# Second attention and the norms with fewer steps, chunk 0 first and chunks 2 and 3 beside the first spline jobs

### What is the reference?

```python
# t: tokens x 128
u = ln(t)                                    # (t - mean) / sqrt(var + 1e-5) over the 128 channels
q = u @ Wq + bq; k = u @ Wk + bk; v = u @ Wv + bv
att = softmax(q @ k.T, axis=-1)              # 256 x 256 for each image
col = att.sum(axis=1); scale = col / (1e-9 + col)
y = batch_norm((scale[..., None] * v) @ Wo + bo)
t = t + relu(y) + u
# spline network: u2 = ln(t); h = kan(u2); t = t + kan(h)
def kan_layer(x, grid, w_base, w_spline):
    bases = b_splines(x, grid, 3)            # 8 cubic splines for each feature
    return silu(x) @ w_base.T + einsum('nig,oig->no', bases, w_spline)   # 128 -> 512, then 512 -> 128
```

### What was edited?

- **Norm.** TensorE multiplies with a centring matrix (identity minus 1/128) and gives x minus mean at once, in place of a mean matmul and a VectorE subtraction. ScalarE squares it from PSUM, and a copy (`ln_keep`, VectorE; ScalarE for chunks 1 to 3 of the second norm) brings it to SBUF. The factor is spread over the partitions by four 128-column matmuls of a broadcast column with the identity, in place of a GpSimd product and a 512-column matmul with ones; `key_scales` goes the same way. GpSimd keeps the residual additions alone.
- **Order.** Chunk 0 goes through the attention and the second norm by itself before job 0. Chunk 1's exponentials and what follows stand between the steps of job 0; chunks 2 and 3 are spread over jobs 1 to 5 (`BESIDE`). Every chunk has its own buffers and two PSUM banks; the value matmul comes after the exponentials, as its bank held scores.
- **Tables.** ScalarE's tables are switched by hand at more places (`exp_table`, `sqrt_table`).
- **TensorE.** The first hidden tile takes its base slot last in its first block, and the remaining attention matmuls of chunks 2 and 3 stand within the first and second hidden tiles.

Jobs up to the ring's turn are unrolled on VectorE in the new order. The branch for uneven knots (`general_tiles`), which does not run with these inputs, is changed to match; it and the changed declarations are left out here.

```diff
-        k1, v1, sv, yr = ([take(CH) for u in range(2)] for j in range(4))
-        e1 = [take(2 * BC, N) for u in range(2)]
-        dg1 = [take(CH) for u in range(2)]
-        q1 = [take(CH) for u in range(2)]
+        q1, k1, v1, e1 = [], [], [], []
+        for c in range(NC):
+            if c == NC - 1:
+                sq = take(T)
+                used[0] = 3 * NBAS * CH + RING * SLOTS * CH + MT * CH
+            q1.append(take(CH))
+            k1.append(take(CH))
+            v1.append(take(CH))
+            e1.append(take(2 * BC, N))
         used[0] = 0
         ring = take(RING, SLOTS, CH)
...
-            return 3 * (c % 2) + j
+        LN1_BANKS = ((1, 2), (4, 5), (0, 3), (6, 7))
+        L1_BANKS = ((1, 2), (4, 5), (6, 7), (4, 5))
+        def ln_bank(j, c, i):
+            return ps[:, (LN1_BANKS, L1_BANKS)[j][c][i if j == 0 else 1 - i], :]
+        def l1_bank(c, i):
+            return ps[:, L1_BANKS[c][i], :]
...
-            nc.tensor.matmul(ps[:, LN_BANKS[j][c][0], :], mean_w[:, :], chunk(src, c), start=True, stop=True)\
-                .then_inc(s_ln[j]["mean_ps"], 1)
         def ln_centre(eng, j, c, src):
-            eng.wait_ge(s_ln[j]["mean_ps"], c + 1)
-            nc.vector.tensor_tensor(chunk(xc, c), chunk(src, c), ps[:, LN_BANKS[j][c][0], :], ALU.subtract)\
-                .then_inc(s_ln[j]["centred"], 1)
+            nc.tensor.matmul(ln_bank(j, c, 0), centre_w[:, :], chunk(src, c), start=True, stop=True)\
+                .then_inc(s_ln[j]["centred_ps"], 1)
+        def ln_keep(eng, j, c):
+            eng.wait_ge(s_ln[j]["squared"], c + 1)
+            if j == 1 and c > 0:
+                ins = nc.scalar.activation(chunk(xn, c), ln_bank(j, c, 0), ACT.Copy)
+            else:
+                ins = nc.vector.tensor_copy(chunk(xn, c), ln_bank(j, c, 0))
+            ins.then_inc(s_ln[j]["kept"], 1)
+        def ln_sq(j, c):
+            if j == 0:
+                return chunk(sq, c)
+            return k1[c] if c < 2 else chunk(xn, c - 2)
         def ln_square(eng, j, c):
-            eng.wait_ge(s_ln[j]["centred"], c + 1)
-            nc.scalar.activation(chunk(sq, c), chunk(xc, c), ACT.Square).then_inc(s_ln[j]["squared"], 1)
+            eng.wait_ge(s_ln[j]["centred_ps"], c + 1)
+            nc.scalar.activation(ln_sq(j, c), ln_bank(j, c, 0), ACT.Square).then_inc(s_ln[j]["squared"], 1)
         def ln_var(eng, j, c):
             eng.wait_ge(s_ln[j]["squared"], c + 1)
-            at = LN_BANKS[j][c][2]
             for m in range(CH // P):
-                ins = nc.tensor.matmul(ps[:, LN_BANKS[j][c][1], at + m:at + m + 1], chunk(sq, c)[:, m * P:(m + 1) * P], mean_w[:, 0:1],
+                ins = nc.tensor.matmul(ln_bank(j, c, 1)[:, m:m + 1], ln_sq(j, c)[:, m * P:(m + 1) * P], mean_w[:, 0:1],
                                        start=True, stop=True)
             ins.then_inc(s_ln[j]["var_ps"], 1)
-        def ln_sd(eng, j, c, n=1):
-            eng.wait_ge(s_ln[j]["var_ps"], c + n)
-            nc.scalar.activation(devs(c, n), ps[:, LN_BANKS[j][c][1], 0:n * (CH // P)], ACT.Sqrt, bias=eps[:, 0:1])\
-                .then_inc(s_ln[j]["sd"], n)
-        def ln_inv(eng, j, c, n=1):
-            eng.wait_ge(s_ln[j]["sd"], c + n)
-            nc.vector.reciprocal(devs(c, n), devs(c, n)).then_inc(s_ln[j]["inv"], n)
-        def ln_diag(eng, j, c):
+        def ln_sd(eng, j, c):
+            eng.wait_ge(s_ln[j]["var_ps"], c + 1)
+            nc.scalar.activation(devs(c), ln_bank(j, c, 1)[:, 0:CH // P], ACT.Sqrt, bias=eps[:, 0:1])\
+                .then_inc(s_ln[j]["sd"], 1)
+        def ln_inv(eng, j, c):
+            eng.wait_ge(s_ln[j]["sd"], c + 1)
+            nc.vector.reciprocal(devs(c), devs(c)).then_inc(s_ln[j]["inv"], 1)
+        def on_rows(out, columns):
+            for m in range(CH // P):
+                ins = nc.tensor.matmul(out[:, m * P:(m + 1) * P], columns[:, m:m + 1].to_broadcast([P, P]), ident,
+                                       start=True, stop=True)
+            return ins
+        def ln_bcast(eng, j, c):
             eng.wait_ge(s_ln[j]["inv"], c + 1)
-            nc.gpsimd.tensor_tensor(chunk(sq, c).rearrange("p (b n) -> p b n", n=P),
-                                    ident.unsqueeze(1).to_broadcast([P, CH // P, P]),
-                                    devs(c).unsqueeze(2).to_broadcast([P, CH // P, P]), ALU.mult).then_inc(s_ln[j]["diag"], 1)
-        def ln_bcast(eng, j, c):
-            eng.wait_ge(s_ln[j]["diag"], c + 1)
-            nc.tensor.matmul(ps[:, LN_BANKS[j][c][3], :], ones[:, :], chunk(sq, c), start=True, stop=True)\
-                .then_inc(s_ln[j]["bcast_ps"], 1)
+            on_rows(ln_bank(j, c, 1), devs(c)).then_inc(s_ln[j]["bcast_ps"], 1)
         def ln_scale(eng, j, c):
+            eng.wait_ge(s_ln[j]["kept"], c + 1)
             eng.wait_ge(s_ln[j]["bcast_ps"], c + 1)
-            nc.vector.tensor_tensor(chunk(xn, c), chunk(xc, c), ps[:, LN_BANKS[j][c][3], :], ALU.mult)\
+            nc.vector.tensor_tensor(chunk(xn, c), chunk(xn, c), ln_bank(j, c, 1), ALU.mult)\
                 .then_inc(s_ln[j]["done"], 1)
...
+            nc.gpsimd.tensor_scalar(centre_w[:, :], ident, -1.0 / P, None, ALU.add).then_inc(s_cw, 1)
...
-            def residual(c):
+            for c in range(NC):
                 pool.wait_ge(s_ln[0]["done"], c + 1)
                 nc.gpsimd.tensor_tensor(chunk(t2, c), chunk(x, c), chunk(xn, c), ALU.add).then_inc(s_zx, 1)
-            def scale_diag(c):
-                pool.wait_ge(s_scl, c + 1)
-                nc.gpsimd.tensor_tensor(dg1[c % 2].rearrange("p (b n) -> p b n", n=P),
-                                        ident.unsqueeze(1).to_broadcast([P, 2 * BC, P]),
-                                        col[:, 2, c % 2, :].unsqueeze(2).to_broadcast([P, 2 * BC, P]), ALU.mult).then_inc(s_dg, 1)
-            for c in range(NC):
-                ln_diag(pool, 0, c)
-            residual(0)
-            residual(1)
-            scale_diag(0)
-            scale_diag(1)
-            residual(2)
...
             def relu_out(c):
                 act.wait_ge(s_sv, c + 1)
-                if c >= 2:
-                    act.wait_ge(s_t2, c - 1)
-                nc.scalar.activation(yr[c % 2], sv[c % 2], ACT.Relu, bias=bn[:, 3:4], scale=bn[:, 2:3]).then_inc(s_yr, 1)
-            for c in range(NC):
-                ln_square(act, 0, c)
-                if c >= 1:
-                    ln_sd(act, 0, c - 1)
+                nc.scalar.activation(v1[c], v1[c], ACT.Relu, bias=bn[:, 3:4], scale=bn[:, 2:3]).then_inc(s_yr, 1)
+            def exp_table():
+                nc.scalar.activation(touch[:, 0:1], eps[:, :], ACT.Exp)
+            def sqrt_table():
+                nc.scalar.activation(touch[:, 1:2], eps[:, :], ACT.Sqrt)
+            def chunk_1_exps():
+                exp_table()
+                exps(1)
+            def chunk_1_deviation():
+                sqrt_table()
+                ln_sd(act, 1, 1)
+            def squares_of(c):
+                ln_square(act, 1, c)
+                ln_keep(act, 1, c)
+            def deviations():
+                ln_sd(act, 1, 2)
+                ln_sd(act, 1, 3)
+            ln_square(act, 0, 0)
+            ln_square(act, 0, 1)
+            ln_sd(act, 0, 0)
+            ln_square(act, 0, 2)
             qk_out(0)
-            ln_sd(act, 0, NC - 1)
-            nc.scalar.activation(touch[:, 0:1], eps[:, :], ACT.Exp)
+            ln_sd(act, 0, 1)
+            exp_table()
+            exps(0)
             output_out(0)
+            ln_square(act, 0, 3)
+            sqrt_table()
+            ln_sd(act, 0, 2)
+            relu_out(0)
             qk_out(1)
-            output_out(1)
-            exps(0)
-            exps(1)
-            relu_out(0)
-            relu_out(1)
-            qk_out(2)
-            output_out(2)
+            ln_sd(act, 0, 3)
             ln_square(act, 1, 0)
-            qk_out(3)
-            output_out(3)
-            ln_square(act, 1, 1)
-            exps(2)
-            exps(3)
-            nc.scalar.activation(touch[:, 1:2], eps[:, :], ACT.Sqrt)
-            ln_sd(act, 1, 0, 2)
-            def last_squares():
-                ln_square(act, 1, 2)
-                ln_square(act, 1, 3)
-            def last_deviation(c):
-                ln_sd(act, 1, c)
-            def last_relus():
-                relu_out(2)
-                relu_out(3)
-            beside_first = {1: (last_relus,),
-                            NG - 1: (last_squares, lambda: last_deviation(2), lambda: last_deviation(3))}
+            ln_sd(act, 1, 0)
+            BESIDE = {0: {0: (chunk_1_exps,), 1: (lambda: output_out(1),), 2: (lambda: relu_out(1),),
+                          3: (lambda: squares_of(1), chunk_1_deviation)},
+                      1: {0: (lambda: qk_out(2), lambda: qk_out(3)), 1: (lambda: exps(2),), 2: (lambda: exps(3),)},
+                      2: {0: (lambda: output_out(2), lambda: output_out(3))},
```

(308 more changed lines are left out.)

45 lines of the change are left out of this document (15 added, 30 removed).

### What did one profiled run look like?

The page is one execution under the profiler, slowest core; times in us unless marked ns, Lnnn a source line. Parts: engine busy times, 40 slices in busy tenths (PEclk is TensorE's granted clock), DMA queues, the critical chain, the costliest instruction groups (busy, mean ns, idle before and its releaser), DMA issues.

```text
span 497.3 us, 3980 instructions
## 1 busy us (share of the span) xinstructions
PE 403.2 (81%) x1018; PEld 188.1 (38%) x1018; DVE 440.6 (89%) x557; ACT 373.7 (75%) x534; POOL 33.0 (7%) x37
## 2 busy tenths in 40 slices
PE   3999929398997599799999999964899956656574
PEld 2334525264582344344444444421344412212121
DVE  4999999663436899999999999999999999999996
ACT  1574343526366989998999989988998899989980
POOL 7000012022311200000000000000000000000000
PEclk9999968699887599999999999999899998898979
DMA  8500000000000000000000000000000000000000
GB/s 314 225 0 2 0 0 0 2 0 0 1 0 1 0 1 1 0 0 0 1 1 0 0 0 1 0 0 22 0 0 0 0 0 21 1 0 21 0 1 22
DMA packets 3200, 7.93 MB, mean 16 GB/s; under 512 B 368, under 2 KB 2672, under 8 KB 2928
## 3 DMA queue, kind: packets, MB, share of 16 engines
q1 hardware_dynamic: 2608, 7.08, 3.6%
q10 hardware_dynamic: 576, 0.66, 0.5%
HBM read 6.69 MB, written 1.05 MB: 16 GB/s over the span
## 4 chain that ended last, share of the span: by engine, by line
DVE 48%; PE 35%; issue 6%; ACT 6%; DVEq 2%; DMA 1%; SPq 0%; ACTq 0%
PE ps L929 13%; PE ps L957 12%; DVE arena L1240 10%; DVE arena L1238 10%; DVE arena L1049 9%; DVE arena L1255 6%; DVE arena L1257 3%; PE ps L837 2%; PE ps L856 2%; ACT x L599 2%; DVE arena L1232 2%; ACT arena L573 1%; DMA x<-in_x 1%; PE ps L316 1%; PE ps L800 1%
## 5 line engine op out<-in xcount | busy, mean ns | idle before, releaser
L957 PE MATMUL ps<-arena,w 128*128 128x512 f32 (+1 forms) x288 | 138.8, 631 | 46.3 <-DVE arena L1255 32.4
L957 PEld LDWEIGHTS ps<-arena,w 128*128 128x128 f32 x288 | 54.7, 198 | 129.9 <-issue 91.3
L572 ACT ACTIVATE arena<-arena 128x1024 f32<-128x1024 f32 x80 | 83.9, 1049 | 25.6 <-DVE arena L1232 23.8
L1240 DVE SCALAR_TENSOR_TENSOR arena<-arena,kn 128x1024 f32<-128x1024 f32 x80 | 102.9, 1286 | 0.0
L929 PE MATMUL ps<-arena,w 128*128 (+1 forms) x216 | 96.8, 610 | 5.9 <-ACT arena L642 3.5
L1238 DVE TENSOR_TENSOR arena<-arena 128x1024 f32<-128x1024 f32 x80 | 97.3, 1216 | 0.0
L573 ACT ACTIVATE arena<-arena,kn 128x1024 f32<-128x1024 f32 x80 | 90.7, 1134 | 0.0
L599 ACT ACTIVATE x<-arena,neg_knots 128x512 f32 (+1 forms) x128 | 84.4, 707 | 0.0
L1255 DVE SCALAR_TENSOR_TENSOR arena<-arena 128x1024 f32 (+1 forms) x60 | 73.2, 1220 | 3.2 <-DVE arena L1240 2.6
L929 PEld LDWEIGHTS ps<-arena,w 128*128 128x128 f32 x216 | 42.1, 195 | 60.5 <-issue 56.2
L1232 DVE TENSOR_SCALAR arena<-x,kn 128x1024 f32<-128x1024 f32 x60 | 48.3, 805 | 2.2 <-ACT x L599 2.2
(11 more groups left out here) (166 smaller groups left out, 354.3 us busy)
## 6 DMA issues: line engine op xcount, KB each, us to landing
w<-in_w SPq DMA_DIRECT2D x2, 2304.0 KB, 13.5
x<-in_x SPq DMA_DIRECT2D x4, 256.0 KB, 5.6
out<-t SPq DMA_DIRECT2D x4, 256.0 KB, 2.2
arena<-in_wa ACTq DMA_DIRECT2D x1, 288.0 KB, 5.3
arena<-in_wb SPq DMA_DIRECT2D x1, 256.0 KB, 6.5
consts<-in_consts ACTq DMA_DIRECT2D x1, 192.0 KB, 4.2
arena<-in_consts ACTq DMA_DIRECT2D x1, 136.0 KB, 6.8
vecs<-in_vecs ACTq DMA_DIRECT2D x1, 28.0 KB, 5.9
```

The lines of the kernel that those rows point to most:

```text
L572: nc.scalar.activation(outer[:, g], neg[:, g], ACT.Square).then_inc(s_uv, 1)
L957: ins = nc.tensor.matmul(out_bank(c), w2[:, m, k, :], operand(n0 + m, k), start=(m == 0 and k == 0), stop=(m == MT - 1 and k == SLOTS - 1))
L1240: nc.vector.scalar_tensor_tensor(inner[:, g], neg[:, g], kn[:, 0:1], inner[:, g], ALU.add if g < NG - 1 else ALU.subtract, ALU.mult)\
```

### How fast was the old version?

| | before |
|---|---|
| median of 3 runs | 499.45 us (499.20 to 499.54) |
| the profiled execution's own time | 499.08 us |
| span of its trace | 497.3 us |
| VectorE (DVE) busy | 440.6 us, 89% |
| TensorE (PE) busy | 403.2 us, 81% |
| ScalarE (ACT) busy | 373.7 us, 75% |
| GpSimd (POOL) busy | 33.0 us, 7% |
| mean granted TensorE clock | 0.928 of 2.4 GHz |

### What was predicted before the run?

ScalarE, not VectorE, was to set jobs 0 to 5, and VectorE the later jobs. From 499.45 us, 22 came off for the earlier start and 19 on for the longer six jobs: about 496.5 us, between 489 and 503.

### Did it help?

Run time went up by 1.4%.

The changed kernel took 506.90 us (median of four executions, 506.74 to 507.19), the kernel before 499.49 us: a ratio of 1.0145, with a 95% interval of 1.0133 to 1.0158. It is slower by 7.4 us. The profiled execution took 506.74 us, with a span of 504.9 us.

The account below looks back on a forecast made before the run.

Parts of the forecast that it names:

- The start of job 0: Before the first spline job: chunk 0 alone, with shorter steps of about 31 us, starts it near 130, 22 us earlier.
- The later jobs: The spline jobs after jobs 0 to 5: they stay as they are, with no change in time.
- ScalarE's work in jobs 0 to 5: Six spline jobs: 27 us of moved work with the old remainder, on 6 x 14.4 us of its own, about 114 us.
- The in-order waits: Within jobs 0 and 1: maxima behind cubes and chunk 1's chain through TensorE add 5 us or so.
- the strongest way to the other side: Start and first jobs: in-order waits cost 5 us more, start only 20 us earlier, about 503 us; slower overall given 0.26.

### Why was the prediction wrong?

Forecast were 496.5 us, between 489 and 503, and faster; measured were 506.9 us, slower.

- **The start of job 0: right.** The forecast was that chunk 0 alone, with the shorter norm, brings the first spline job from 152 to 130 us. The trace has 130.68 against 152.40.
- **The later jobs: right.** They were to stay as they are, and from job 6 to the end both kernels take 244.7 us.
- **ScalarE's work in jobs 0 to 5: right.** The forecast was about 114 us, so that ScalarE, not VectorE, sets them. Its busy time there is 112.8 us (91.8 before). Nearly all of the 21.7 us that the earlier start gives is taken back by these 20.9 us of work. Seven table loads of 1.28 us lie in the six jobs, where one lay before; five further ones were forecast, and six came. With Square and Identity in place of the functions that need other tables (softmax and deviations of three chunks left out), ScalarE had 8.2 us less to do, and the kernel took 498.95 us in the median and 500.86 us in the profiled execution.
- **The in-order waits: this step failed.** Every engine runs its instructions in program order, so a moved step waits behind what stands ahead of it on the other engines. The term for that was "5 us or so", sized for jobs 0 and 1; it measured 16.4 us of waits on ScalarE, 11.4 more: 11.0 us in jobs 0 and 1, 3.3 in job 3 and 2.1 in jobs 4 and 5. The six jobs took 129.5 us where 119 were forecast, and that is the error of the total. Named by what came last: 4.7 us for the maxima of chunks 2 and 3, which VectorE takes behind its cubes; 6.3 us in chunk 1's chain in job 0 (value matmul, scaled output, residual and centring, on TensorE and VectorE in turn); 3.3 us for centring matmuls in job 3, which I had not looked for, as they stand within a hidden tile that itself began only after ScalarE's late copies.
- **TensorE's clock was not in the sum.** I laid chunk 1's chain out without asking at what clock TensorE would run beside a single spline job. Its granted clock was 0.50 (1.2 GHz) from 136 to 164 us, behind and between waits, and the six steps of the chain took 13.2 us. With 11 idle matmuls (nothing reads their results) put into TensorE's waits they took 8.8 us and the kernel 503.25 us in place of 506.90. This is not a cost beside the 16.4 us of waits but a part of them: with the idle matmuls they were 12.8 us.
- **Of the strongest way to the other side, one part came, at twice its size, and the other did not.** It was told as 5 us more of in-order waits and a start 2 us later, about 503 us (the sum is 503.5). The waits were 11.4 us more and the start was on time.

The main cause of the 7.4 us: the change moves work from a stretch in which ScalarE mostly waited into six jobs in which ScalarE was already busy for 91.8 of 100.2 us; ScalarE becomes the one that sets them, with 20.9 us more work, which uses up the 21.7 us, and it waits 8.1 us more than before, which is the loss. The waits account for the times, step by step: 16.4 us of them and 506.90 us in the changed kernel; 12.8 us and 503.25 us with the 11 idle matmuls; 8.4 us and 498.69 us with the idle matmuls and the exponentials one step later. In this last kernel ScalarE did the same work (112.4 us), and the kernel took as much as the one before (ratio 0.9995, 0.9972 to 1.0017).

What stays open: with the exponentials one step later but no idle matmuls the median was 506.63 us, no gain, and only the single profiled execution, with a higher granted clock, took 500.47. Whether the gain needs the higher clock, and why, is not shown, as no execution at the lower clock was traced. Nor does the mean clock settle a time: the four executions of the changed kernel lie within 0.5 us at mean clocks of 0.902 to 0.919. How much the shorter norm brings by itself was not run; from the first x1 to the end of chunk 0's first norm the traces have 8.1 us after and 9.5 before.

### What carries over to other kernels?

When work is moved from a waiting stage to beside a busy one, make the sum of the second busiest engine too, table loads included: here the engine with 87% in the late stage had 8 us of room in six jobs and was given 21. Then walk through each moved step and ask behind what it stands in the other engines' order, all along the moved stretch and not just at its start; in these runs such waits cost their length, or moved to the next place. A chain of small matmuls between long waits should be costed at the lower clock: here it took 13.2 us at 0.50 and 8.8 us with the waits filled.

### What did the runs show of the hardware?

- Matmuls that compute nothing made the kernel faster: 11 more of them (22 records, 0.59 us each in the median) took 3.65 us off; the granted clock was 1.00 for part of job 0, where it had been 0.50.
- The granted clock differs between executions of the same kernel: ten of the kernel in which ScalarE keeps one table took 498.1 to 504.7 us at mean clocks of 0.931 to 0.904, while the kernel before stayed within 498.8 to 500.4 us, at 0.917 to 0.931.
- No time beside its 1283 ns shows at a table load. In the changed kernel's timeline of ScalarE below, the load begins 0.02 us behind the end of the Abs that started at 130.68 and took 1.33, and the next instruction follows it at once. The Trainium skill, "ScalarE: Activation LUTs", section "What ACT_TABLE_LOAD costs", gives the same 1283 ns and about 1380 ns of drain beside it. Here the measurement decides: no gap stands beside the load, and without six loads and two small activations of 0.2 us (6 x 1.28 + 0.4 is 8.1 us) the kernel took 8.0 us less in the median and 5.9 less between the profiled executions.

```profile
132.03 1.28 ACT L495 ACT_TABLE_LOAD   x1
133.32 0.20 ACT L495 ACTIVATE touch<-eps 128x1 f32<-128x1 f32 x1
133.43 0.46 ACT L486 ACTIVATE arena<-ps,nmax 128x256 f32<-128x256 f32 x1
```
